# Two layers over eight graphs on one core: picked rows in tiles 10 to 15 of every batch, and their 0/1 matrices built one tile ahead

## The chip, the core and the metric

The kernel runs on one core of one Trainium2 chip. The metric is the time of one execution in device microseconds, as the median of several runs. Engines are named TensorE (PE in the profile), VectorE (DVE), ScalarE (ACT), GpSimd (POOL) and SyncE (SP, which here only issues DMAs).

## The reference

Eight graphs of 2048 nodes with 256 features are taken through two layers. The first layer gathers, for each node, its 25 lowest-numbered neighbours and takes their maximum; the second is an attention over the whole graph with a softmax down the columns. Both normalise their input first and add their result to it.

```python
def first_layer(A, X, W, b):                       # X is max(layernorm(x), 0)
    mask = A != 0
    scores = where(mask, -arange(N), -inf)
    vals, idx = top_k(scores, 25)                  # the 25 lowest node numbers
    feats = where(valid, X[idx], -inf)             # gathered rows
    agg = feats.max(axis=2)                        # and 0 too, where a node has 25 neighbours or fewer
    return relu(concat([X, agg]) @ W + b)

def second_layer(inp, adj, W, a):                  # inp is max(layernorm(x), 0)
    h = inp @ W
    e = leaky_relu((h @ a1)[:, :, None] + (h @ a2)[:, None, :], 0.4)
    att = softmax(where(adj > 0, e, -1e20), axis=1)
    return gelu(att @ h)

x = x + first_layer(adj, max(layernorm(x), 0), ...)
x = x + second_layer(max(layernorm(x), 0), adj, ...)
```

## The kernel before

A batch is one graph; it has 16 tiles of 128 nodes. The engines run 128 steps, one for each tile of each batch, and a last part for the second layer of the last batch. Step v (tile t = v mod 16 of batch b) does three things at once: it finishes the first layer of tile v, it prepares the neighbour lists of later tiles, and it does two items of the second layer of batch b - 1. Of that second layer, a batch has 16 items in a first sweep (steps 0 to 7) and reuses their stored halves in a second sweep (steps 8 to 15): VectorE and ScalarE make the values of an item (`item_value`, `item_leaky`, L939 to L976) in the first sweep only, and TensorE multiplies them by rows of h (`av`, L1277) in both.

The order of the work is written out by hand, one program for each engine, and every engine runs its own in order. Semaphores join them. What the change touches lies along this path:

- VectorE's `search` (L829) finds the 25 node numbers of a tile two tiles ahead, `top2` and `idx`, and counts `idx_ready`.
- GpSimd (L475) issues one indirect DMA for each of the 25 columns of a tile: a row of the table for every one of the 128 nodes. They go in two chunks, 13 columns into `gb[0]` and 12 into `gb[1]`, each of which exists once: a chunk of the next tile is issued when VectorE has taken the maximum of this one (`chunk_max`, L882). The first chunk's maximum of tile v + 1 stands near the end of VectorE's step v, the second chunk's opens step v + 1, and with it the tile's `hl` is whole.
- TensorE then transposes `hl` (L1350), multiplies by the layer's weights (L1354), and VectorE adds x and takes statistics (L1170 on). After `search` and `normaliser` ScalarE makes y (L669), TensorE transposes it (L1369) and multiplies by the second layer's weights.
- In tiles 1 to 15 of the first batch two of the 25 columns are not gathered but picked (`picks`, L212). TensorE spreads the two columns of node numbers over all partitions (`spread`, L1239, a matmul for each); VectorE compares them with the place of every row and so builds a 0/1 matrix of 128 x 2048 for each (`one_hot`, L895); TensorE multiplies each matrix by the 16 row tiles of the batch (`pick`, L1252; 16 matmuls, which the profile shows as 32); ScalarE copies the picked rows into free places of `gb[1]` (`copy_picks`, L607), and the second chunk's maximum waits for that copy. The matrices lie in `s1_all` and `edges`, which the second layer uses from the next batch on. The rows are those of the first batch in `h_all`.
- For later batches the code has the rows' place already: `rows_of` (L230) names `val`, SyncE has a load of the batch's table into it in step 8 (L402), and `pick` waits for it. As `picks` gives nothing there, none of it runs.
- SyncE issues all plain DMAs in order, among them the load of two tiles of x rows of the next batch (`load_xn`, L278), which in steps 6 to 13 stands near the head of the step that uses it, and the load of edge tiles for the second layer (`load_edge`, L291); ahead of the last batch's second layer, that one waits until every pick is done, since a matrix may lie in `edges`.

Of the kernel before, what the change touches and what calls it, by code (L numbers as in the profile page):

```python
# [24 lines left out]
fp32 = mybir.dt.float32  # L25
# [7 lines left out]
P = 128  # L33
# [3 lines left out]
KEEP = 25  # L37
# [32 lines left out]
def graph_layers(nc, x, adj, W0, b0, W1, a1, const_f, const_i, out):  # L70
    ctx = ExitStack()
    with ctx:
# [54 lines left out]
        cand2 = sb("cand2", [P, KEEP, WORD], fp32)  # L127
        top2 = [sb(f"top2_{u}", [P, 32], fp32) for u in range(2)]
        place = sb("place", [P, TILES], fp32)
# [82 lines left out]
        def picks(g):  # L212

            return 2 if 1 <= g < TILES else 0

# [58 lines left out]
        def _(sp):  # L274
# [70 lines left out]

            def step(b, tb, t, n, a, l, e, w, last, new, old):

# [10 lines left out]
                if old and before:  # L358
                    load_p(it - 1, 1)
                    if last and t == 15:  # L360
                        load_p(it, 0)
                if n:
                    m = (b + 1) * PAIRS + t - N_FIRST

                    sp.wait_ge(hn_stored[u], (b + 1) * 64 + (t - N_FIRST) // 2 * 16)
                    load_xn(m, xn[u][:, :, :], xn_in[u])
                if e:
# [11 lines left out]
                if l and not (b == NB - 1 and t == 15):  # L379

                    sp.wait_ge(S["cat_transposed"], v)
                    sp.wait_ge(S["stats_ready"], PAIRS + v)
                    if t == 15:
                        for k in range(2):

                            sp.wait_ge(hn_stored[k], b * 64 + 128)
                        load_l(1 - tb, b + 1, 0, 0)
                    else:
                        load_l(tb, b, t + 1, (t + 1) % 2)
                if old and not before and l:  # L390
                    store_p(it - 2, 0)
# [16 lines left out]
                if n:  # L408
                    if t == N_FIRST:

                        sp.wait_ge(maxed[1], b * TILES + 1)
                        sp.wait_ge(S["cat_transposed"], b * TILES)
                    store_hn(1 - tb, t - N_FIRST, m, u, xn[u][:, :, :])
                if t % 4 == 3 and l and not (last and t == 15):
# [14 lines left out]
            def round_(b, tb, first=False, last=False):  # L429

                for t in range(TILES):
                    step(b, tb, t, n=0 <= t - N_FIRST < PAIRS and not last, a=not (last and t >= 10),
                         l=True, e=(t == 15 and not last) or (not first and t < 7),
                         w=not first and not (b == 1 and t == 0), last=last, new=not first,
                         old=not first and not (b == 1 and t == 0))
# [69 lines left out]
        def _(act):  # L505
# [234 lines left out]
            def last_batch():  # L740
# [15 lines left out]
                for q in range(8):  # L756
# [3 lines left out]
                                         ).then_inc(bank_gelu, 1)  # L760

            round_(0, first=True)
            round_(1)
# [7 lines left out]
        def _(dve):  # L771
# [57 lines left out]
            def search(o, a, u, find_words, find_nodes):  # L829
# [23 lines left out]
                if find_nodes:  # L853
                    dve.wait_ge(order, nn)
                    nn = o.mark(V.max(top2[u][:, 0:8], nodes))
                for r in range(1, 4):
# [3 lines left out]
                    if find_nodes:  # L860
                        dve.wait_ge(order, nn)
                        nn = o.mark(V.match_replace(work, top2[u][:, 8 * r - 8:8 * r], nodes if r == 1 else work, 0.0))
                    if find_words and r < 3:
# [5 lines left out]
                    if find_nodes:  # L869
                        dve.wait_ge(order, nn)  # L870
                        nn = o.mark(V.max(top2[u][:, 8 * r:8 * r + 8], work))
                if find_words:
# [4 lines left out]
                if find_nodes:  # L877
                    dve.wait_ge(order, nn)
                    V.tensor_scalar(idx[u][:, :], top2[u][:, 0:KEEP], -1.0, float(N), ALU.mult, ALU.add
                                    ).then_inc(S["idx_ready"], 1)  # L880
# [13 lines left out]

            def one_hot(g, i):  # L895

                dve.wait_ge(S["keys_spread"], picked_before(g + 1))
                dve.wait_ge(S["picked"], picked_before(g))
                V.tensor_tensor(onehot[i].rearrange("p (m n) -> p m n", n=P),
                                spread_keys[i].unsqueeze(1).to_broadcast([P, TILES, P]),  # L900
                                place[:, :].unsqueeze(2).to_broadcast([P, TILES, P]), ALU.is_equal
                                ).then_inc(S["onehot_ready"], 1)

# [16 lines left out]
            for k in range(2):  # L920
# [9 lines left out]
                dve.wait_ge(order, n)  # L930
            V.engine_nop().then_inc(S["weights_ready"], 1)
            read_words(o, 1)
            search(o, 1, 0, True, False)
            read_words(o, 2)
            search(o, 2, 1, True, True)
            chunk_max(o, 0, 0)
            end_order(o)

# [181 lines left out]
            def step(o, b, i, u, t, n, words, nodes, l, g, new, old, fl):  # L1120
# [36 lines left out]
                if l:  # L1157
                    if n:
# [4 lines left out]
                        n3 = o.mark(V.bn_stats(bn6[:, 1, :], xn[u][:, 1, :]))  # L1163
                    if v < LAST:
                        for k in range(picks(v + 1)):
                            one_hot(v + 1, k)
                    dve.wait_ge(S["out0_done"], v + 1)
# [30 lines left out]
                if new and not sweep:  # L1198
                    item_leaky(o, it, 0)
                if v == LAST:  # L1200
                    early_leaky(1)
# [25 lines left out]
        def _(pe):  # L1227
# [11 lines left out]
            def spread(g):  # L1239

                for i in range(picks(g)):
# [3 lines left out]
                    if g >= TILES:  # L1245
                        pe.wait_ge(S["leaky_ready"], g // TILES * TILES)
                    ins = T.matmul(spread_keys[i], top2[g % 2][:, k:k + 1].to_broadcast([P, P]), ident, start=True, stop=True)
                    if i == picks(g) - 1:
# [92 lines left out]
            def step(b, i, u, t, a, l, old):  # L1341
                v = b * TILES + i * 2 + u
                it = (b - 1) * 32 + i * 4 + u * 2
                spread(v + 1)
                if l:
# [20 lines left out]
                if l:  # L1366
                    pe.wait_ge(S["y1_ready"], v + 1)
                    for k in range(2):
                        ins = T.transpose(ps_t[:, k * P:(k + 1) * P], y1[:, k * P:(k + 1) * P], ident)  # L1369
                    ins.then_inc(S["y1_transposed"], 1)  # L1370
                if picks(v + 1) > 1:
                    pick(v + 1, 1)
# [55 lines left out]
            pe.wait_ge(S["ones_ready"], 1)  # L1428
            pe.wait_ge(S["zeros_ready"], 1)
            for a in range(4):  # L1430
                transpose_signs(a, 0)
                transpose_signs(a, 1)
                make_words(a)
            pe.wait_ge(S["consts_in"], 16 * 3)
            pe.wait_ge(S["weights_in"], 16 * 4)
# [51 lines left out]
```

## Time and profile before

| | |
|---|---|
| median of 3 runs | 4229.86 us (4225.71 to 4233.76) |
| the profiled execution | 4237.53 us, of which the span in the profile is 4235.6 us |
| granted clock of TensorE, mean | 0.757 |
| busy: TensorE | 2843.2 us (67%) |
| busy: VectorE | 3413.7 us (81%) |
| busy: ScalarE | 2018.3 us (48%) |
| busy: GpSimd | 3053.6 us (72%) |
| gathers of GpSimd (L498) | 3166 and 4 more of the last tile |

A busy share is a mean over stages with different limits. Idle time of an engine stands in the page beside the group of instructions that it precedes, with what ended it; "issue" there means that the engine waited for nothing that the profile shows. The stages are told apart by the timelines of single steps.

### The profile page before, as it was taken

To read this page: it belongs to the slowest core of one execution; us is meant where nothing else is said; L and a number is where in the kernel's file an instruction comes from. 1 tells how busy PE (TensorE), PEld (TensorE's weight loads), DVE (VectorE), ACT (ScalarE), POOL (GpSimd) and SP (SyncE) were. 2 spreads that over 40 slices of the span, in tenths; PEclk is the share of its full clock that TensorE was granted. 3 is DMA by queue.
4 is the path that set the end of the run, shared out by engine and by line. 5 is a ranking of instruction groups with operands and counts; after the bars stand their busy time and mean duration, and the time that the engine had idled before them with its cause. 6 is when DMAs were issued, how large, how long until landed. Compare 5 with 4: busy or idle time off the path is not lost. (4 is left out here: it accounts for less than half of the span.)

```text
span 4235.6 us, 46406 instructions
## 1 busy us (share of the span) xinstructions
PE 2843.2 (67%) x14588; PEld 2155.5 (51%) x14588; DVE 3413.7 (81%) x7244; ACT 2018.3 (48%) x2719; POOL 3053.6 (72%) x3176
## 2 busy tenths in 40 slices
PE   4878846666666666666666666667666666666679
PEld 3666634444444454445544444445444445444458
DVE  6878789966998669986799767997689966898666
ACT  4323356533665236653366424663356632665236
POOL 5776677777777777777777777777777777777740
PEclk9988867777777777777777777767777777777779
DMA  6554566666666666666666666666666666666641
GB/s 221 162 177 151 168 192 212 215 219 221 198 214 212 222 215 205 214 226 223 203 213 205 227 220 199 213 206 223 224 210 214 215 219 209 215 221 194 188 154 49
DMA packets 411355, 856.34 MB, mean 202 GB/s; under 512 B 66851, under 2 KB 247974, under 8 KB 394726
## 3 DMA queue, kind: packets, MB, share of 16 engines
q0 software_dynamic: 152160, 415.70, 31.7%
q1 hardware_dynamic: 258950, 437.67, 30.6%
q8 instruction: 117, 1.92, 0.2%
q14 instruction: 128, 1.05, 0.1%
HBM read 710.50 MB, written 142.61 MB: 201 GB/s over the span
## 5 line engine op out<-in xcount | busy, mean ns | idle before, releaser
L498 POOL DMA_INDIRECT gb<-h_table,idx x3166 | 3048.7, 963 | 1033.6 <-issue 954.6
L1285 PE MATMUL ps_av<-hz,lk 128*128 128x256 f32 x3584 | 1070.1, 464 | 85.9 <-DVE hz L985 85.8
L892 DVE TENSOR_REDUCE hl<-gb 128x256 f32<-128x3328 f32 x127 | 734.8, 5786 | 342.6 <-DMA gb<-h_table,idx 304.0
L1285 PEld LDWEIGHTS ps_av<-hz,lk 128*128 128x128 f32 x3584 | 843.3, 242 | 306.2 <-issue 154.9
L892 DVE TENSOR_REDUCE gb<-gb 128x256 f32<-128x3328 f32 x128 | 748.4, 5847 | 4.8 <-DMA gb<-h_table,idx 4.8
L1354 PE MATMUL ps_l<-w,hcat 128*128 128x256 f32 x1016 | 455.2, 626 | 85.7 <-ACT hcat L654 85.7
L1350 PE MATMUL ps_l<-cf,hl 128*128 128x128 f32 x508 | 112.0, 361 | 573.6 <-issue 493.1
L654 ACT COPY hcat<-ps_l 128x512 f32<-128x512 f32 x127 | 74.5, 586 | 741.6 <-PE ps_l L1350 741.6
L515 ACT ACTIVATE sg<-ps_c 128x1024 bf16<-128x1024 bf16 x256 | 260.2, 1017 | 331.5 <-PE ps_c L1235 320.9
L1354 PEld LDWEIGHTS ps_l<-w,hcat 128*128 128x128 f32 x1016 | 309.5, 319 | 193.2 <-ACT hcat L654 128.5
L1350 PEld LDWEIGHTS ps_l<-cf,hl 128*128 128x128 f32 x508 | 73.0, 180 | 618.6 <-issue 618.6
L598 ACT ACTIVATE ps_n<-val,s2p 128x512 f32<-128x512 f32 x448 | 291.7, 685 | 153.8 <-DVE lk L974 153.7
L1235 PE MATMUL ps_c<-cb,sg 128*128 128x128 bf16 x2048 | 169.8, 230 | 270.6 <-ACT stage L518 240.7
L974 DVE SCALAR_TENSOR_TENSOR lk<-val,ps_n 128x512 f32<-128x512 f32 x448 | 288.5, 684 | 21.0 <-ACT ps_n L598 20.8
L1235 PEld LDWEIGHTS ps_c<-cb,sg 128*128 128x128 bf16 x2048 | 136.2, 102 | 314.5 <-issue 276.9
L948 DVE CUSTOM_DVE_ANT_0 val<-nbt,s_all 128x512 f32<-128x512 bf16 x448 | 282.9, 683 | 1.2 <-DVE s_all L1002 1.0
L1378 PE MATMUL ps_l<-w,h1t 128*128 128x257 f32 x508 | 246.9, 636 | 42.4 <-ACT h1t L679 42.4
L1170 DVE SCALAR_TENSOR_TENSOR x<-ps_l,xl 128x256 f32<-128x256 f32 x127 | 53.6, 422 | 259.4 <-PE ps_l L1355 259.1
L518 ACT ACTIVATE stage<-ps_c 128x1024 uint8<-128x1024 bf16 x256 | 260.0, 1016 | 0.0
L510 ACT ACTIVATE sg<-ad 128x2048 bf16<-128x2048 int32 x128 | 243.7, 1904 | 7.1 <-DMA ad<-in_adj 7.0
L604 ACT ACTIVATE lk<-lk,nb 128x2048 f32<-128x2048 f32 x112 | 223.6, 1997 | 5.3 <-DVE lk L974 5.3
L583 ACT ACTIVATE nbt<-edges 128x2048 bf16<-128x2048 uint8 x112 | 212.7, 1899 | 15.3 <-DVE m_p L948 15.2
(181 smaller groups left out, 4002.2 us busy)
## 6 DMA issues: line engine op xcount, KB each, us to landing
ad<-in_adj SPq DMA_DIRECT2D x128, 1024.0 KB
p_rest<-lk SPq DMA_DIRECT2D x112, 512.0 KB, 3.5
lk<-p_rest SPq DMA_DIRECT2D x112, 512.0 KB, 4.2
gb<-h_table,idx POOLq DMA_INDIRECT x3166
edges_t<-stage SPq DMA_DIRECT2D x32, 1024.0 KB
edges<-edges_t SPq DMA_DIRECT2D x64, 512.0 KB, 6.6
xl<-in_x SPq DMA_DIRECT2D x128, 128.0 KB
hl<-h_table SPq DMA_DIRECT2D x128, 128.0 KB
```

What stands on the lines that cost most here:

```text
L498: pool.indirect_dma_start(gb[c][:, s + (c > 0), :], None, table[tb], bass.IndirectOffsetOnAxis(idx[u][:, k:k + 1], 0)).then_inc(gathered[c ...
L510: nc.scalar.activation(sg[:, :], ad[u][:, :], ACT.Sign).then_inc(S["signed"], 1)
L515: nc.scalar.activation(bits[:, tiles, :], sgt.rearrange("p (m n) -> p m n", n=P), ACT.Square).then_inc(S["bits_ready"], 1)
L518: nc.scalar.activation(stage[:, tiles, col:col + P], sgt.rearrange("p (m n) -> p m n", n=P), ACT.Relu).then_inc(S["edges_ready"], 1)
L598: nc.scalar.activation(ps_n[:, k % 2 * PIECE:(k % 2 + 1) * PIECE], val[jj][:, p:p + PIECE], ACT.Relu, scale=1 - SLOPE, bias=s2p[:, bass.ds ...
L892: V.tensor_reduce(dst, gb[c][:, :, :].rearrange("p k c -> p c k"), AX.X, ALU.max).then_inc(maxed[c], 1)
L948: ins = V.tensor_tensor_reduce(out=val[jj][:, p:p + PIECE], in0=nbt[:, p:p + PIECE], in1=s1_all[:, p:p + PIECE], scale=1.0, scalar=-3e38, ...
L974: ins = V.scalar_tensor_tensor(out=q[:, p:p + PIECE], in0=val[jj][:, p:p + PIECE], scalar=SLOPE, in1=ps_n[:, k % 2 * PIECE:(k % 2 + 1) * P ...
L1235: ins = T.transpose(sgt[:, m * P:(m + 1) * P], sg[:, (half * PAIRS + m) * P:(half * PAIRS + m + 1) * P], identb)
L1285: ins = T.matmul(ps_av[:, k * C:(k + 1) * C], lk[jj][:, k * P:(k + 1) * P], hz[jj][:, :], start=False, stop=False)
L1354: T.matmul(ps_l[:, 0:C], hcat[:, k, :], w0[:, k, :], start=k == 0, stop=False)
L1378: T.matmul(ps_l[:, 0:C + 1], h1t[:, k, :], w1[:, k, :], start=k == 0, stop=k == 1)
```

## The change

`picks` gives one column in tile 0 and two in tiles 1 to 15 of the first batch, and one in tiles 10 to 15 of the others: 43 columns more are picked, and not gathered. In the later batches SyncE's load of the rows into `val` (two DMAs of 1 MB in step 8) now runs. The spread of a tile's columns moves from the head of TensorE's step to the place behind the transposes of y, one step earlier; the matrices are built at the end of VectorE's step, likewise one step earlier, where they stood in its middle. The picks keep their places in TensorE's step: the first between the two halves of the sign transposes, the second behind the transposes of y, and now behind the spread. `top2` exists once instead of twice. The load of x rows moves ahead, into the step before. In the prologue TensorE spreads and picks tile 0's column between the sign transposes of tiles 0 to 3 and spreads tile 1's behind them.

```diff
         def picks(g):
-            return 2 if 1 <= g < TILES else 0
+            if g < TILES:
+                return 2 if g else 1
+            return 1 if g % TILES >= 10 else 0
...
-                if n:
-                    m = (b + 1) * PAIRS + t - N_FIRST
-                    sp.wait_ge(hn_stored[u], (b + 1) * 64 + (t - N_FIRST) // 2 * 16)
-                    load_xn(m, xn[u][:, :, :], xn_in[u])
                 if e:
...
                         load_l(tb, b, t + 1, (t + 1) % 2)
+                if n_next:
+                    sp.wait_ge(hn_stored[1 - u], (b + 1) * 64 + (t + 1 - N_FIRST) // 2 * 16)
+                    load_xn((b + 1) * PAIRS + t + 1 - N_FIRST, xn[1 - u][:, :, :], xn_in[1 - u])
...
-            def one_hot(g, i):
-                dve.wait_ge(S["keys_spread"], picked_before(g + 1))
-                dve.wait_ge(S["picked"], picked_before(g))
-                V.tensor_tensor(onehot[i]..., ALU.is_equal).then_inc(S["onehot_ready"], 1)
+            def one_hots(g):
+                for i in range(picks(g)):
+                    dve.wait_ge(S["keys_spread"], picked_before(g + 1))
+                    dve.wait_ge(S["picked"], picked_before(g))
+                    V.tensor_tensor(onehot[i]..., ALU.is_equal).then_inc(S["onehot_ready"], 1)
...
             V.engine_nop().then_inc(S["weights_ready"], 1)
+            one_hots(0)
             read_words(o, 1)
...
             chunk_max(o, 0, 0)
+            one_hots(1)
...
-                    if v < LAST:
-                        for k in range(picks(v + 1)):
-                            one_hot(v + 1, k)
                     dve.wait_ge(S["out0_done"], v + 1)
...
                 if new and not sweep:
                     item_leaky(o, it, 0)
+                if v + 2 <= LAST:
+                    one_hots(v + 2)
...
             def step(b, i, u, t, a, l, old):
-                spread(v + 1)
                 if l:
...
                     ins.then_inc(S["y1_transposed"], 1)
+                if v + 2 <= LAST:
+                    spread(v + 2)
                 if picks(v + 1) > 1:
                     pick(v + 1, 1)
...
             for a in range(4):
-                transpose_signs(a, 0)
-                transpose_signs(a, 1)
+                if a == 1:
+                    spread(0)
+                if a == 3:
+                    pick(0, 0)
+                for half in range(2):
+                    transpose_signs(a, half)
                 make_words(a)
+            spread(1)
```

ScalarE also copies tile 0's picked rows ahead of its first step.

## Rows read from the trace of the kernel before

**Rows 1.** The page's groups: line, operation, count, busy us, mean ns, idle before, releaser.
```profile
L498 POOL DMA_INDIRECT gb<-h_table,idx x3166 | 3048.7, 963 | 1033.6 <-issue 954.6
```

**Rows 2.** Stretch of five late tiles: length, gathers' busy (count), granted clock, DMA share, GB/s.
```profile
2402.18:2559.08 156.90, 118.78 (x126) 0.73 0.67 219
```

**Rows 3.** Timeline of VectorE, batch 3, tile 14: start, duration, [idle before and what ended it].
```profile
2021.13 5.72 DVE L892 TENSOR_REDUCE hl<-gb 128x256 f32<-128x3328 f32 x1 [5.32 <-DMA gb<-h_table,idx]
```

**Rows 4.** Timeline of TensorE, the step before that.
```profile
1995.55 1.09 PE L1350 MATMUL ps_l<-cf,hl 128*128 128x128 f32 x4 [5.57 <-issue]
...
2007.99 1.01 PE L1235 MATMUL ps_c<-cb,sg 128*128 128x128 bf16 x8 [2.12 <-ACT stage L518]
2010.48 0.69 PE L1369 MATMUL ps_l<-cf,y 128*128 128x128 f32 x2 [1.48 <-ACT y L669]
```

**Rows 5.** Timeline of all engines, first batch, the step of tile 4.
```profile
180.48 5.74 DVE L892 TENSOR_REDUCE hl<-gb 128x256 f32<-128x3328 f32 x1 [4.31 <-DMA gb<-h_table,idx]
...
180.74 0.61 PE L1247 MATMUL ps_n<-cf,top 128*128 128x128 f32 x4
...
186.32 1.08 PE L1350 MATMUL ps_l<-cf,hl 128*128 128x128 f32 x4 [4.98 <-DVE hl L892]
186.47 2.28 DVE L899 TENSOR_TENSOR s_all<-ps_n,place 128x2048 f32<-128x2048 f32 x1
...
193.01 7.14 PE L1261 MATMUL ps_n<-h_all,s_all 128*128 128x256 f32 x32
...
200.35 5.89 DVE L892 TENSOR_REDUCE gb<-gb 128x256 f32<-128x3328 f32 x1
...
201.40 7.09 PE L1261 MATMUL ps_n<-h_all,edges 128*128 128x256 f32 x32
...
209.20 5.80 DVE L892 TENSOR_REDUCE hl<-gb 128x256 f32<-128x3328 f32 x1 [2.95 <-ACT gb L611]
```

**Rows 6.** Stretches of the first batch: length, busy of each engine, granted clock, DMA.
```profile
64.21:489.77 425.56, 349.06 (x1953) 282.54 (x1954) 340.83 (x578) 128.67 (x207) 306.02 (x323) 0.87 0.52 164
...
186.32:192.56 6.24, 5.56 (x15) 3.65 (x15) 4.63 (x3) 2.39 (x2) 4.74 (x5) 0.54 0.53 156
193.01:208.49 15.48, 14.96 (x84) 12.87 (x82) 13.01 (x35) 4.92 (x8) 11.26 (x13) 1.00 0.51 164
```

**Rows 7.** Waits of VectorE, 64.21 to 489.77: us in total, times, longest.
```profile
DVE hl L892 <- ACT gb L611: 31.8, 10, 4.1
DVE bn L1162 <- DMA xn<-in_x: 26.8, 7, 6.9
```

**Rows 8.** Timeline of TensorE: second pick of tile 5's step, first of tile 10's.
```profile
229.22 7.09 PE L1261 MATMUL ps_n<-h_all,edges 128*128 128x256 f32 x32
...
375.93 9.07 PE L1261 MATMUL ps_n<-h_all,s_all 128*128 128x256 f32 x32
```

**Rows 9.** Timeline of VectorE and TensorE in the prologue.
```profile
37.27 0.42 DVE L827 TENSOR_TENSOR wv<-ps_c,wb 128x256 f32<-128x256 f32 x1 [5.88 <-ACT wb L523]
...
49.07 1.03 PE L1235 MATMUL ps_c<-cb,sg 128*128 128x128 bf16 x8 [2.27 <-ACT sg L510]
...
56.63 1.20 PE L1247 MATMUL ps_n<-cf,top 128*128 128x128 f32 x4
...
64.21 5.72 DVE L892 TENSOR_REDUCE hl<-gb 128x256 f32<-128x3328 f32 x1 [5.00 <-DMA gb<-h_table,idx]
```

**Rows 10.** Timeline, batch 3, steps 8 and 9; last, a DMA issue, KB, us to landing.
```profile
1860.30 0.32 SPq L338 DMA_DIRECT2D p_rest<-lk  x1
...
1879.71 0.61 PE L1235 MATMUL ps_c<-cb,sg 128*128 128x128 bf16 x8
...
xo<-x_rows SPq DMA_DIRECT2D x15, 1024.0 KB, 7.7
```

**Rows 11.** Timeline of step 126, TensorE and SyncE.
```profile
4071.87 5.97 PE L1285 MATMUL ps_av<-hz,lk 128*128 128x256 f32 x16
...
4078.82 0.98 SPq L293 DMA_DIRECT2D edges<-edges_t  x2
```

More of the change, by code:

```diff
@@ L127, in graph_layers @@
         cand2 = sb("cand2", [P, KEEP, WORD], fp32)
-        top2 = [sb(f"top2_{u}", [P, 32], fp32) for u in range(2)]
+        top2 = sb("top2", [P, 32], fp32)
         place = sb("place", [P, TILES], fp32)
@@ L344, in load_p, with step @@
                 sp.dma_start(lk[jj][:, 0:HALF], p_rest[i % 32 - 16]).then_inc(p_in[jj], 16)
-            def step(b, tb, t, n, a, l, e, w, last, new, old):
+            def step(b, tb, t, n, n_next, a, l, e, w, last, new, old):
                 v = b * TILES + t
@@ L412, in step @@
                         sp.wait_ge(S["cat_transposed"], b * TILES)
-                    store_hn(1 - tb, t - N_FIRST, m, u, xn[u][:, :, :])
+                    store_hn(1 - tb, t - N_FIRST, (b + 1) * PAIRS + t - N_FIRST, u, xn[u][:, :, :])
                 if t % 4 == 3 and l and not (last and t == 15):
@@ L431, in round_ @@
                 for t in range(TILES):
-                    step(b, tb, t, n=0 <= t - N_FIRST < PAIRS and not last, a=not (last and t >= 10),
+                    step(b, tb, t, n=0 <= t - N_FIRST < PAIRS and not last,
+                         n_next=0 <= t + 1 - N_FIRST < PAIRS and not last, a=not (last and t >= 10),
                          l=True, e=(t == 15 and not last) or (not first and t < 7),
@@ L760, in last_batch @@
                                          ).then_inc(bank_gelu, 1)
+            if picks(0):
+                copy_picks(0)
             round_(0, first=True)
@@ L854, in search @@
                     dve.wait_ge(order, nn)
-                    nn = o.mark(V.max(top2[u][:, 0:8], nodes))
+                    nn = o.mark(V.max(top2[:, 0:8], nodes))
                 for r in range(1, 4):
@@ L861, in search @@
                         dve.wait_ge(order, nn)
-                        nn = o.mark(V.match_replace(work, top2[u][:, 8 * r - 8:8 * r], nodes if r == 1 else work, 0.0))
+                        nn = o.mark(V.match_replace(work, top2[:, 8 * r - 8:8 * r], nodes if r == 1 else work, 0.0))
                     if find_words and r < 3:
@@ L870, in search @@
                         dve.wait_ge(order, nn)
-                        nn = o.mark(V.max(top2[u][:, 8 * r:8 * r + 8], work))
+                        nn = o.mark(V.max(top2[:, 8 * r:8 * r + 8], work))
                 if find_words:
@@ L878, in search @@
                     dve.wait_ge(order, nn)
-                    V.tensor_scalar(idx[u][:, :], top2[u][:, 0:KEEP], -1.0, float(N), ALU.mult, ALU.add
+                    V.tensor_scalar(idx[u][:, :], top2[:, 0:KEEP], -1.0, float(N), ALU.mult, ALU.add
                                     ).then_inc(S["idx_ready"], 1)
@@ L892, in chunk_max @@
                 V.tensor_reduce(dst, gb[c][:, :, :].rearrange("p k c -> p c k"), AX.X, ALU.max).then_inc(maxed[c], 1)
-            def one_hot(g, i):
-                dve.wait_ge(S["keys_spread"], picked_before(g + 1))
-                dve.wait_ge(S["picked"], picked_before(g))
[L899 to L902, printed above, removed]
+            def one_hots(g):
+                for i in range(picks(g)):
+                    dve.wait_ge(S["keys_spread"], picked_before(g + 1))
+                    dve.wait_ge(S["picked"], picked_before(g))
+                    V.tensor_tensor(onehot[i].rearrange("p (m n) -> p m n", n=P),
+                                    spread_keys[i].unsqueeze(1).to_broadcast([P, TILES, P]),
+                                    place[:, :].unsqueeze(2).to_broadcast([P, TILES, P]), ALU.is_equal
+                                    ).then_inc(S["onehot_ready"], 1)
             o = Order(order)
@@ L1246, in spread @@
                         pe.wait_ge(S["leaky_ready"], g // TILES * TILES)
-                    ins = T.matmul(spread_keys[i], top2[g % 2][:, k:k + 1].to_broadcast([P, P]), ident, start=True, stop=True)
+                    ins = T.matmul(spread_keys[i], top2[:, k:k + 1].to_broadcast([P, P]), ident, start=True, stop=True)
                     if i == picks(g) - 1:
@@ L1429, in _ @@
             pe.wait_ge(S["zeros_ready"], 1)
+            pe.wait_ge(S["consts_in"], 16 * 3)
             for a in range(4):
-                transpose_signs(a, 0)
-                transpose_signs(a, 1)
+                if a == 1:
[4 more added lines that the diff above has]
+                    transpose_signs(a, half)
                 make_words(a)
-            pe.wait_ge(S["consts_in"], 16 * 3)
+            spread(1)
             pe.wait_ge(S["weights_in"], 16 * 4)
```

## The prediction

> **What bounds the kernel now.** I read the page first, then the gathers alone, then the waits and the timelines of one step of each kind. By the busy shares of the table above VectorE leads GpSimd; the reader is to see that the gathers' group on GpSimd carries 954.6 us of "issue" idle besides its 3048.7 busy, that is, some 4003 of 4235.6 us in which GpSimd issues one gather after another and waits for nobody [rows 1]. Five tiles of a later batch show it bare: 156.90 us for 125 gathers (the row's 126th is the one cut by the window's end), 1.255 us each [rows 2]. In the same place VectorE is idle 5.32 us ahead of the second maximum, until a gather lands [rows 3], and TensorE 5.57 us ahead of its transposes [rows 4]. So in tiles 10 to 15 of a later batch a gather less is worth 1.255 us.
>
> The first batch is another matter. Its steps 0 to 13 take 425.56 us [rows 6], 30.40 each, while 23 gathers take 23 x 1.255 = 28.9. There the wait of the second maximum is mostly ended by ScalarE's copy of the picked rows (31.8 us in 10 waits), and 26.8 us go to seven waits for the x rows of the next batch [rows 7]. The loop that closes there, in the step of tile 4, is: maximum, transposes, layer product, pick, y transposes, second pick, copy, next maximum [rows 5].
>
> **First batch, the step.** Both matrices of a tile are now built at the end of VectorE's step, for the tile after next, and each build waits until all picks of the tile before are done, since the two buffers exist once. TensorE ends those picks with the second one, after the y transposes of the same step. Take the step of tile 4, with time 0 at the start of its second maximum (180.48). The second pick ends at 201.40 + 7.09 = 208.49, that is 28.01. The keys' spread moves ahead of it, 0.61 [rows 5], so 28.6. VectorE has ended its first-chunk maximum at 25.8 (200.35 + 5.89) and stands. Then two builds: one takes 2.28 as a row, and two back to back 4.5 (a row's duration overlaps its neighbour by 0.1). With 0.1 to notice the pick, the next maximum starts at 33.2. Queued behind the waiting build on VectorE is just that maximum, and for it wait TensorE's transposes and, through its buffer, GpSimd's second chunk of the next tile. ScalarE's copy (0.6) falls beside the builds. In the middle of the step the builds leave a place that cost nothing: from 186.47 they lay beside TensorE's transposes and product, which end at 192.6 [rows 5, 6]. The x rows' loads, now issued a step ahead, end the 26.8 us of waits [rows 7]; that is inside 33.2, since the step of tile 4 has no such wait. So 14 x (33.2 - 30.4) = +39.2 us. GpSimd, at 28.9, is not what is late.
>
> This takes the clock of that step: product at a granted 0.54, picks at 1.00, that is nearly all at 1.2 GHz and all at 2.4 GHz [rows 6]. TensorE stood 4.98 us before those transposes; afterwards it will stand longer, since the maximum starts 4.6 after the last pick instead of 0.7 (208.49 to 209.20). Bounds: a step at the higher clock throughout, as that of tile 5 (second maximum at 209.20, second pick ends 236.31, 27.1), gives 27.1 + 0.6 + 4.6 = 32.3, +26.6 in all; a first pick of 9.07 as in the step of tile 10 instead of 7.14 [rows 5, 8] gives 35.1, +65.8. I take the row with the longest idle time before it, tile 4's.
>
> Beside the rows, the Trainium skill ("TensorE: Matmul & The Clock Gate", section "HAM oscillation — how this bites in real kernels") says that a matmul loop which stands for data between tiles falls back to the lower clock at every tile. By that rule the longer wait would cost the first picks their speed, the sum's upper bound; the trace bears it out for the product (0.54) and not for the picks behind it (1.00).
>
> **Prologue.** Tile 0 gets one pick, put ahead of the sign transposes of tile 3, at 46.8. TensorE comes from the lower clock, so the pick takes about 9.1 us (9.07 is the nearest row [rows 8]); the transposes start at 55.9 instead of 49.07, 6.8 later, and all that follows on TensorE up to the spread of tile 1 with them: that ends near 64.6 instead of 57.83 (56.63 + 1.20) [rows 9]. VectorE reaches its two builds for tile 1 earlier than that and stands for the spread; they end near 69.0 at most, and the second maximum, which started at 64.21 [rows 9], starts then. A part of the spread may run at the higher clock behind the pick, so I take +4.2. At least nothing, at most 6. The build for tile 0 itself (2.28) falls into the 5.88 us in which VectorE waits for the words of tile 1 [rows 9], and costs nothing; without that cover it would cost its 2.28.
>
> **Later batches.** 42 gathers go, 6 a batch; 41 of them lie before the last tile's maximum. VectorE's build (2.28) fits into its 5.32 of idle [rows 3]. TensorE gets 32 matmul instructions of a pick, 7.1 at the higher clock, and 0.3 of a spread; it now stands 2.12 and 1.48 between there and the y transposes and 5.57 before the next transposes [rows 4], 9.2 together, against 7.4 plus the 1.25 by which the step shortens. So -41 x 1.255 = -51.5. If that cover is gone (picks of 9.07), about 1.5 us of each step go back, and the term is near zero; I keep half, -26, as its weaker end.
>
> For each of these batches SyncE also loads 2 MB of the normalised rows, issued behind the p store of step 8 (1860.30); the leaky step that the load waits for lies ahead of that store, so it waits no further. Two transfers of the kind of xo's 1 MB (7.7 us to land) would be there by 1876, and the first pick comes after the signs at 1879.71 [rows 10]: no wait. Behind them in SyncE's queue stand the store of the normalised x rows and, in step 9, the next load of x rows, which is needed a step later. The gathers share the DMA engines with it. Those are busy 0.67 of the time [rows 2], so a third is free for the 2 MB; I take zero, and as bounds zero and 2 us a batch, 14 (an eighth of the two transfers' 15.4 us; no row of the kernel before shows such a load beside a step 9).
>
> The x rows' earlier loads bring nothing here: VectorE's waits for them lie in the steps that GpSimd bounds.
>
> **End.** In the last batch the edge tiles of the first two groups are loaded when tile 127 has been picked. TensorE's step 126 runs its first product over p until 4077.84, and the edges were issued at 4078.82 [rows 11]; the pick (7.1) comes between, so the edges leave near 4085, and the masks, the first values and the last chunk's maximum behind them shift: +6.2. From nothing to 7.4.
>
> **Sum.** 4.2 + 39.2 - 51.5 + 6.2 = -1.9. From the profiled execution's 4237.5 us that is 4235.6; it lies 7.7 above the median of the runs, 4229.9, so 4228.
>
> **Rivals.**
> 1. The lower clock reaches the first batch's picks. For it: the step of tile 10, after 3.7 us of idle, has a first pick of 9.07 [rows 8]. Against: tile 4's, after 4.98. The place is TensorE between product and y transposes; from the first pick's 7.14 it needs 0.75 us more in each of the 14 steps to be slower by over 0.2% (14 x 0.75 = 10.5 against 8.5 + 1.9). At 35.1 us a step the time is 4228 + 26.6 = 4255: slower.
> 2. The first batch runs at the higher clock throughout (32.3) and the end hides the pick: -12.6 - 6, 4209: faster. For it: the fast steps, such as tile 5's; against: TensorE's wait before the transposes grows from there.
> 3. The late picks don't pay in full: TensorE's cover of 9.2 fails or the 2 MB hold up gathers. Half of the gain and 4 us of DMA: 4228 + 26 + 4 = 4258. For it: the margin of TensorE is only half a microsecond. Against: TensorE that stands less has more of 2.4 GHz.
> 4. The wait for the picks before the build is not last, say because the first chunk's maximum ends after the picks, and the first batch keeps 30.4 and the prologue its time: the change then only sheds gathers, 4228 - 39 - 4 = 4185. Against: 25.8 stands against 28.6 in each step.
>
> **How the numbers follow.** Forecast 0.42, rival 1 0.20, rival 2 0.20, rival 3 0.10, rival 4 0.08. About 0.2%, 8.5 us, is what a measurement can tell from no change: the forecast is "same" (0.42), rivals 2 and 4 faster (0.28), rivals 1 and 3 slower (0.30). The likeliest case alone spans 4221 to 4238. The range reaches to rivals 2 and 1: 4207 to 4257; outside stay rival 4 and the far end of rival 3.
>
> **What would show it.** In the timeline of the first batch: builds directly ahead of the second maximum, their wait ended by TensorE's pick, step length 33 (30.4: rival 4; 35: rival 1), no wait for x rows. In tiles 10 to 15 of later batches: 24 gathers without a gap, 30.1 us a tile. At the end: edges issued after the last pick. The prediction is wrong if the first batch doesn't grow by 30 to 55 us, or the late tiles don't shrink by 1.25 each.

## The result, and the profile after

The changed kernel is slower: 4268.61 us median (4261.68 to 4283.20) against 4231.68 (4225.71 to 4233.76) of the kernel before, measured beside it, a ratio of 1.0094 with a 95% interval of 1.0064 to 1.0124. That is 37 us, where the forecast was no change; the time lies above the range. The profiled execution of the changed kernel took 4261.68 us (span 4259.8). It was the shortest of its runs, and that of before (4237.53) was longer than all its timed ones, so the two traces differ by 24.2 us only.

The page's group of the gathers shows that the change does what it says (columns as in [rows 1]):

```profile
L500 POOL DMA_INDIRECT gb<-h_table,idx x3124 | 2994.4, 959 | 1111.2 <-issue 952.0
```

42 gathers of this group are gone (the 43rd is the last tile's) and 54.3 us of busy time with them, but GpSimd's idle time has grown by 77.6 us and its "issue" part not at all: it waits for others more than before.

To see where, take the start of each tile's second maximum from VectorE's timeline and compare it with that of before. In us later than before:

| | tile 0 of batch 0 | tile 14 | tile 0 of batch 1 | tile 14 of the last batch | end of the span |
|---|---|---|---|---|---|
| changed kernel | +4.5 | +58.4 | +57.9 | +23.2 | +24.2 |

So the prologue cost 4.5, the first batch 53.9, the later batches gave 35.2 back and the end cost 1.0.

**Prologue.** Timeline of VectorE and TensorE; columns start, duration, instruction, idle time before it and what ended it:

```profile
63.09 1.20 PE L1253 MATMUL ps_n<-cf,top 128*128 128x128 f32 x4
64.33 2.29 DVE L904 TENSOR_TENSOR s_all<-ps_n,place 128x2048 f32<-128x2048 f32 x1 [4.70 <-PE ps_n L1253]
66.54 2.28 DVE L904 TENSOR_TENSOR edges<-ps_n,place 128x2048 f32<-128x2048 f32 x1
68.73 5.72 DVE L896 TENSOR_REDUCE hl<-gb 128x256 f32<-128x3328 f32 x1
```

**First batch.** The timeline of one step, from a second maximum to the next; it answers [rows 5]:

```profile
411.60 5.71 DVE L896 TENSOR_REDUCE hl<-gb 128x256 f32<-128x3328 f32 x1
417.42 1.08 PE L1355 MATMUL ps_l<-cf,hl 128*128 128x128 f32 x4 [7.83 <-DVE hl L896]
...
422.89 1.21 PE L1360 MATMUL ps_l<-bias,ones 1*128 1x256 f32 x2
...
424.87 8.31 PE L1267 MATMUL ps_n<-h_all,s_all 128*128 128x256 f32 x32
...
433.69 0.61 PE L1253 MATMUL ps_n<-cf,top 128*128 128x128 f32 x4
434.13 7.09 PE L1267 MATMUL ps_n<-h_all,edges 128*128 128x256 f32 x32
...
441.33 2.29 DVE L904 TENSOR_TENSOR s_all<-ps_n,place 128x2048 f32<-128x2048 f32 x1 [3.41 <-PE ps_n L1267]
...
443.54 2.28 DVE L904 TENSOR_TENSOR edges<-ps_n,place 128x2048 f32<-128x2048 f32 x1
445.74 5.71 DVE L896 TENSOR_REDUCE hl<-gb 128x256 f32<-128x3328 f32 x1
```

The builds stand directly ahead of the second maximum, and their wait is ended by TensorE's pick. The step is 445.74 - 411.60 = 34.14 long. TensorE is idle 7.83 us ahead of the transposes, where it was 4.98. Its clock behind that wait is in the stretches of the same step (columns as in [rows 6]: length, busy of PE, PEld, DVE, ACT, POOL, granted clock, DMA share, GB/s): transposes and product, first pick, second pick.

```profile
417.42:424.10 6.68, 6.00 (x15) 3.78 (x16) 0.88 (x3) 2.39 (x2) 5.16 (x6) 0.50 0.59 175
424.86:433.17 8.31, 8.31 (x37) 7.04 (x36) 8.12 (x36) 2.83 (x5) 6.48 (x7) 0.86 0.52 165
434.13:441.22 7.09, 7.09 (x41) 6.13 (x40) 3.79 (x1) 1.74 (x3) 1.95 (x3) 1.00 0.11 33
```

0.50 is 1.2 GHz all the way. The first pick begins there and takes 8.31 us; the second, at 2.4 GHz, takes 7.09. VectorE's waits from the first second maximum to that of tile 14 (us in total, times, longest) answer [rows 7]; those for the copy, the gathers and the x rows are gone. The wait for TensorE's product has grown (9.3 us before), as the builds no longer fill it, and one for the second pick has come:

```profile
DVE x L1174 <- PE ps_l L1360: 85.8, 14, 6.7
DVE s_all L904 <- PE ps_n L1267: 49.6, 14, 4.3
```

**Later batches.** From tile 13 on each tile takes about what was forecast. In batch 4 (stretch of tiles 13 to 15):

```profile
2504.60:2594.80 90.20, 76.29 (x444) 62.05 (x443) 66.33 (x128) 29.07 (x49) 68.27 (x72) 0.87 0.69 223
```

72 gathers in 90.20 us are 1.253 each [rows 2], and 30.07 a tile. Tile 9 is another matter, here in batch 3: the load of rows, and the second maximum that follows.

```profile
1905.14 1.48 SPq L406 DMA_DIRECT2D val<-h_table  x2
...
1912.77 5.72 DVE L896 TENSOR_REDUCE hl<-gb 128x256 f32<-128x3328 f32 x1 [4.02 <-DMA gb<-h_table,idx]
1918.60 1.09 PE L1355 MATMUL ps_l<-cf,hl 128*128 128x128 f32 x4 [5.81 <-issue]
...
1924.07 1.22 PE L1360 MATMUL ps_l<-bias,ones 1*128 1x256 f32 x2
```

The load's two DMAs land 9.9 us after their issue in the median:

```profile
val<-h_table SPq DMA_DIRECT2D x2, 1024.0 KB, 9.9
```

and the DMA share is 0.99 to 1.06 meanwhile; behind the wait TensorE's granted clock is 0.51:

```profile
1905.00:1915.00 10.00, 7.72 (x28) 5.80 (x28) 5.94 (x5) 1.81 (x6) 7.56 (x9) 0.82 0.99 308
1910.00:1920.00 10.00, 3.88 (x17) 2.28 (x15) 6.98 (x5) 0.28 (x1) 7.57 (x9) 0.77 1.06 371
1915.00:1930.00 15.00, 10.73 (x25) 6.85 (x26) 9.35 (x26) 7.24 (x7) 11.35 (x13) 0.51 0.69 233
```

**End.** The edges leave right behind the last pick, as forecast:

```profile
4097.74 7.07 PE L1267 MATMUL ps_n<-val,s_all 128*128 128x256 f32 x32
...
4104.90 0.88 SPq L295 DMA_DIRECT2D edges<-edges_t  x2
```

### The profile page after: what moved, and what is told of

It is laid out like the page before. It is cut to its first block and busy times, and to the rows that moved or that the text cites. A ratio compares the mean times of both kernels' runs of the same rounds, so it can differ in the third digit from the quotient of the medians.

```text
span 4259.8 us, 49601 instructions
## 1 busy us (share of the span) xinstructions
PE 3023.4 (71%) x16050; PEld 2345.4 (55%) x16050; DVE 3508.9 (82%) x7287; ACT 2034.3 (48%) x2762; POOL 2998.1 (70%) x3133
## 3 DMA queue, kind: packets, MB, share of 16 engines
q14 instruction: 130, 1.06, 0.1%
## 5 line engine op out<-in xcount | busy, mean ns | idle before, releaser
L500 POOL DMA_INDIRECT gb<-h_table,idx x3124 | 2994.4, 959 | 1111.2 <-issue 952.0
L1291 PE MATMUL ps_av<-hz,lk 128*128 128x256 f32 x3584 | 1025.9, 450 | 79.7 <-DVE hz L992 79.6
L1291 PEld LDWEIGHTS ps_av<-hz,lk 128*128 128x128 f32 x3584 | 810.4, 232 | 283.7 <-issue 145.6
L1359 PE MATMUL ps_l<-w,hcat 128*128 128x256 f32 x1016 | 430.4, 596 | 85.7 <-ACT hcat L656 85.7
L1359 PEld LDWEIGHTS ps_l<-w,hcat 128*128 128x128 f32 x1016 | 291.0, 300 | 187.6 <-ACT hcat L656 127.9
L1267 PE MATMUL ps_n<-val,s_all 128*128 128x256 f32 x1344 | 299.1, 381 | 0.0
L1267 PEld LDWEIGHTS ps_n<-val,s_all 128*128 128x128 f32 x1344 | 252.3, 190 | 32.7
L1385 PE MATMUL ps_l<-w,h1t 128*128 128x257 f32 x508 | 216.0, 567 | 42.0 <-ACT h1t L681 42.0
```

The lines of the kernel that those rows point to most:

```text
L500: pool.indirect_dma_start(gb[c][:, s + (c > 0), :], None, table[tb], bass.IndirectOffsetOnAxis(idx[u][:, k:k + 1], 0)).then_inc(gathered[c ...
L1267: ins = T.matmul(picked_rows[i], onehot[i][:, m * P:(m + 1) * P], rows_of(b, m), start=m == 0, stop=m == TILES - 1)
L1291: ins = T.matmul(ps_av[:, k * C:(k + 1) * C], lk[jj][:, k * P:(k + 1) * P], hz[jj][:, :], start=False, stop=False)
L1359: T.matmul(ps_l[:, 0:C], hcat[:, k, :], w0[:, k, :], start=k == 0, stop=False)
```

## The experiments

The theory: the first batch is lengthened by the two builds behind the picks, and more than forecast because TensorE falls to the lower clock in the longer wait; the late picks pay, and the 2 MB take a part back. The rivals: the builds' place alone does it whatever the clock, or the late picks are what failed.

### The first batch alone, and the late picks alone

The first kernel has no picks in later batches:

```diff
-            return 1 if g % TILES >= 10 else 0
+            return 0
```

> The changed kernel without the picks of tiles 10 to 15 of the later batches (and so without their load of rows); the first batch as changed. Theory (the first batch's loop is longer by the two builds, the later picks give back less than they could): the first batch keeps its 34.1 us steps, the second maximum of tile 16 starts 58 us later than in the kernel before, and the time is 58 to 65 us above it, some 4292. Rival (the first batch is longer, but most of that is hidden behind GpSimd's gathers of the later batches): under 30 us above. Rival (the later picks themselves are the loss): within 10 us of the kernel before.

Measured: 4278.14 us against 4222.3 of before, ratio 1.0128 (1.0111 to 1.0145). That is 54 to 56 us, a little under the 58 to 65 expected; both rivals fall. Tile 14's second maximum is 57.0 later than before, 53.1 of it since tile 0. Against the changed kernel (1.0094, and 1.0090 below) the late picks with their load and the end bring only 14 to 16 us by the ratios.

The second keeps the late picks and the early loads of x rows and puts the first batch back: no pick in tile 0, builds in the middle of the step, spread at the head.

```diff
-                return 2 if g else 1
+                return 2 if g else 0
...
+                    if v + 1 < TILES:
+                        one_hots(v + 1)
                     dve.wait_ge(S["out0_done"], v + 1)
...
-                if v + 2 <= LAST:
+                if TILES <= v + 2 <= LAST:
                     one_hots(v + 2)
...
```

> The first batch as in the kernel before (builds in mid step, spread at the head of the step, tile 0 without a pick), the later batches as changed, the x rows loaded ahead as changed. Theory: the later picks pay, at 1.25 us for each of 41 less about 3 us a batch for the rows' load, so 25 to 35 us below the kernel before, plus up to 15 from the first batch's waits for x rows: 4185 to 4205. Rival (the later picks don't pay, TensorE or the rows' load takes all of it): 4225 to 4235.

Measured: 4185.71 us, ratio 0.9907 (0.9890 to 0.9923), 36.6 us faster than before. Tile 14 is 15.9 earlier than before, which the late picks can't do; the loads of x rows were left to explain it (below). What the change loses against the kernel before is thus the first batch's, wholly; the run takes back its builds, its spread and tile 0's pick together, so it does not tell these apart.

### TensorE kept busy in the first batch

The changed kernel with 28 matmuls of no use at the end of TensorE's steps 0 to 12, where it stands for the next maximum:

```diff
+                if b == 0 and t < 13:
+                    for k in range(28):
+                        T.matmul(ps_av[:, 0:512], identb, cb[:, 0:512], start=True, stop=True)
```

> The changed kernel with 28 matmuls of constants (128x512, bf16) into an unused bank at the end of TensorE's steps 0 to 12 of the first batch, where it stands; their result is not used. Theory (the 0.9 us a step that the forecast missed is the clock: the product at 1.2 GHz, the first pick 8.3 instead of 7.1): the product then runs at 2.4 GHz, the first pick takes 7.1, the steps 32.4 to 32.7 instead of 34.1, 19 us less than the changed kernel: 4249. Rival (the step's length is set by VectorE's chain alone): unchanged steps of 34.1.

Measured: 4221.15 us, ratio 1.000 (0.9987 to 1.0013). Work that computes nothing makes the changed kernel some 40 us faster, twice what the theory expected, and the rival falls: TensorE's time is part of the step. Timeline of a step:

```profile
377.45 6.21 PE L1391 MATMUL ps_av<-cb 128*128 128x512 bf16 x28
379.63 5.81 DVE L896 TENSOR_REDUCE hl<-gb 128x256 f32<-128x3328 f32 x1
...
385.54 0.63 PE L1355 MATMUL ps_l<-cf,hl 128*128 128x128 f32 x4 [1.88 <-issue]
388.77 0.69 PE L1360 MATMUL ps_l<-bias,ones 1*128 1x256 f32 x2
...
389.85 7.14 PE L1267 MATMUL ps_n<-h_all,s_all 128*128 128x256 f32 x32
...
408.29 2.28 DVE L904 TENSOR_TENSOR edges<-ps_n,place 128x2048 f32<-128x2048 f32 x1
```

and the stretch of its transposes and product, at 1.00 where it was 0.50:

```profile
385.54:389.46 3.92, 3.25 (x16) 2.19 (x16) 0.89 (x3) 2.40 (x2) 2.91 (x4) 1.00 0.38 112
```

The first pick begins 10.22 us after the maximum (389.85 - 379.63) instead of 13.27 (424.87 - 411.60), and takes 7.14 instead of 8.31: 4.2 us. From tile 3 to tile 13 a step is 30.8 long instead of 34.15. From the end of the last pick to the next maximum it is still 4.51 us in the mean, the builds and the wait for them, as without the useless matmuls. What these change is that the last pick ends 3.2 us earlier (table below). That doesn't show that the change had lost this time: the kernel before runs its product at a low clock too (0.54 [rows 6]), and no run kept its TensorE busy.

### The late picks without their load

The changed kernel with the 2 MB load cut to one row of each half, so that the late picks multiply rows that were not loaded and the output is not the reference's:

```diff
-                        sp.dma_start(val[half][:, :].rearrange("p (k c) -> p k c", c=C),
-                                     table[tb][half * HALF:(half + 1) * HALF, :].rearrange("(k p) c -> p k c", p=P)
+                        sp.dma_start(val[half][0:1, 0:C], table[tb][half * HALF:half * HALF + 1, :]
```

> The changed kernel with the load of 2 MB of rows in step 8 cut to one row of each half, so that the picks of later batches multiply what lies in val. Theory (the 2 MB hold up the gathers' landing in step 9 and the slow TensorE steps behind): tile 9's second maximum waits 2 us for its gathers instead of 4 to 6, GpSimd no longer waits for the first chunk's maximum of tile 10, and 3 us a batch come back, 20 in all: 4245 to 4250. Rival (TensorE's picks cost the late tiles, not the DMAs): within 5 us of the changed kernel, with GpSimd's waits in tile 11 unchanged.

Measured: 4251.83 us, ratio 1.0061 (1.0044 to 1.0078). The last tile 14 comes 15.4 us earlier than in the changed kernel's trace, and 10.3 earlier than in its second one; 20 were expected. Tile 9 of batch 3, and the DMA share there:

```profile
1909.99 5.82 DVE L895 TENSOR_REDUCE hl<-gb 128x256 f32<-128x3328 f32 x1 [0.37 <-DMA gb<-h_table,idx]
```

```profile
1905.00:1915.00 10.00, 7.87 (x37) 5.91 (x33) 9.60 (x5) 2.69 (x8) 7.56 (x9) 0.78 0.68 204
1910.00:1920.00 10.00, 7.01 (x27) 4.87 (x26) 7.06 (x5) 3.90 (x5) 7.56 (x9) 0.81 0.73 237
```

A wait of 0.37 instead of 4.02, a share of 0.73 instead of 1.06: the load holds up the gathers. Over the seven batches tile 9 waits 0 to 1.7 us without the load; with it 3.3 to 6.0 in the changed kernel's first trace, 0.2 to 5.7 in the second. GpSimd's waits in tile 11 (below) are still there, as the rival said, so the load is not all that the late tiles lose.

### On one chip: the change again, x rows alone, and the load split

Four kernels side by side. The changed kernel again:

> The changed kernel once more, beside the variants on the same chip. Both theories: 0.6 to 1.2% slower than the kernel before, the second maximum of tile 14 some 58 us later than before, that of tile 126 some 23 to 28 later.

Measured: 4260.26 us against 4224.2, ratio 1.0090 (1.0072 to 1.0108); tile 14 56.8 later, the last 18.1, less than the 23 to 28 expected.

The kernel before with the loads of x rows moved ahead, and nothing else:

> The kernel before, with the one edit that the loads of x rows are issued a step earlier. Theory: the 26.8 us that VectorE waits for x rows in the first batch lie on its loop and go, the second maximum of tile 14 starts 12 to 18 us earlier, the time is 12 to 18 us less (ratio 0.996 to 0.997). Rival: those waits stand in front of what the gathers or the copy would bound anyway, and the lead at tile 14 of the kernel with the late picks alone came from elsewhere: tile 14 within 4 us of before, ratio 0.999 to 1.001.

Measured: 4204.65 us, ratio 0.9957 (0.9942 to 0.9971), 19.6 us less, slightly more than expected. Tile 14 is 15.3 us earlier; from tile 3 to tile 13 a step takes 29.4 instead of 30.8. VectorE's waits in the first batch:

```profile
DVE hl L892 <- ACT gb L611: 46.7, 13, 4.5
DVE x L1170 <- PE ps_l L1355: 14.6, 13, 1.7
DVE hl L892 <- DMA gb<-h_table,idx: 10.0, 2, 5.0
```

No wait for x rows is left; a part of the 26.8 us has turned into more waiting for the copy (46.7 for 31.8 [rows 7]).

The late picks alone, with the first half of the rows' load some 20 us earlier in SyncE's order (it waits for the last leaky step but one) and the second where both were:

```diff
                 if old and not before and l:
                     store_p(it - 2, 0)
+                if new and t == 8 and picks_before((b + 1) * TILES) > picks_before(b * TILES):
+                    load_rows(b, tb, 0)
...
+                    load_rows(b, tb, 1)
```

> The late picks alone, first batch as before, x rows ahead, and of the batch's 2 MB of rows the first MB is issued some 20 us earlier, in front of step 8's load of p, the second where it was. Theory: what the load takes back is a pile-up behind the two DMAs (gathers that land 3 to 6 us late in tile 9); with half of it earlier the wait of tile 9 falls below 2.5 us and 1 to 1.5 us a batch come back, 7 to 10 us against the late picks alone (ratio 0.988 to 0.990). Rival: the bytes cost what they cost wherever they lie, the wait goes to tile 8 in part: within 3 us of the late picks alone (0.991).

> The late picks alone with the first batch as before and x rows ahead, once more as the measure for the split load: 0.990 to 0.992 of the kernel before. Set against the kernel with nothing but x rows ahead it gives what the late picks are worth with their load: theory 17 to 25 us, 2.4 to 3.6 a batch; rival (picks pay in full, 1.255 each): 50.

Measured: split 4189.80 us, ratio 0.9928 (0.9908 to 0.9947); unsplit 4192.87, ratio 0.9927 (0.9910 to 0.9945). The same, against the theory: in the split kernel tile 9's second maximum still waits 5.68, 6.01 and 1.21 us in batches 1 to 3 (3.15, 1.73, 3.53 unsplit), over all seven batches 4.8 in the mean, 2.8 unsplit. So half the load 20 us earlier does not shorten the wait. The rival had the time right, but none of the wait went to tile 8, which waits 0.15 us at most; whether the bytes cost the same at every other place is not shown. Against the kernel with x rows alone the late picks bring 11.8 us by the medians and 23.0 at the last tile 14 by the traces, where 17 to 25 were expected; in the earlier set the ratios put it at 21 (0.9907 against 0.9957).

### A second loss of the late picks

With late picks GpSimd also stands still ahead of one gather of tile 11, in batches 2 and 6, here in the changed kernel's second trace:

```profile
3460.41 0.95 POOL L500 DMA_INDIRECT gb<-h_table,idx  x1 [0.30 <-issue]
3466.79 0.94 POOL L500 DMA_INDIRECT gb<-h_table,idx  x1 [5.43 <-issue]
```

```profile
3455.00:3466.00 11.00, 10.88 (x54) 9.08 (x55) 8.00 (x37) 4.51 (x7) 4.83 (x6) 1.00 1.02 340
```

The profile names nothing that it waits for. The DMA share is 1.02 there; without late picks no gather waits so. These two places are not the only ones: in some traces it also stands over 2 us in tile 3 of batches 2 or 6, tile 12 of 3 or 7 and tile 13 of 4, at the same gathers each time. All such stalls are 14.5 us in the changed kernel's first trace, 9.6 in its second, and 13.7 in the kernel without the load. Since the gather has the same number in every run, its own code was a rival, and 60 empty instructions ahead of the first gather shift that:

```diff
+            for _ in range(60):
+                pool.engine_nop()
```

> The late picks alone (first batch as before, x rows ahead) with 60 empty instructions ahead of GpSimd's first gather, in the time in which it waits for the table anyway. In every run with late picks GpSimd stands 2.3 to 5.5 us ahead of gathers 1051 and 2627 (one more where tile 0 has no pick), in tile 11 of batches 2 and 6, with nothing in the profile that it waits for. Theory: that place comes from the plain transfers of steps 10 and 11, with a DMA share near 1: the stall stays at tile 11 of batches 2 and 6, the time at 0.991 to 0.993 of the kernel before. Rival: it comes from a place in GpSimd's own code: the stall moves some gathers ahead or vanishes, and with it up to 9 us (0.990 to 0.991).

Measured: 4201.05 us against 4222.84, ratio 0.9942 (0.9923 to 0.9962), a little more than either side expected. The stall stands at the same gather:

```profile
3407.44 0.94 POOL L502 DMA_INDIRECT gb<-h_table,idx  x1 [0.30 <-issue]
3412.86 0.94 POOL L502 DMA_INDIRECT gb<-h_table,idx  x1 [4.48 <-issue]
```

with a DMA share of 1.04:

```profile
3402.00:3413.00 11.00, 10.54 (x53) 8.75 (x54) 7.97 (x38) 4.56 (x6) 5.00 (x7) 1.00 1.04 349
```

That speaks against the code. It does not show the crowd of transfers to be the cause: over other such stalls the share is low (0.27 in 3.68 us of the unsplit late picks, tile 12 of batch 7; 0.20 in 2.38 us of the kept-busy kernel, tile 11 of batch 2), and at 1.06 in tile 9 above GpSimd goes on issuing. What it waits for, and why at these gathers, stays open.

## Why the prediction was wrong

Two terms of the sum were mis-sized: the step of the first batch, by 14.7 us, and the late picks, by 28 to 40. In the late picks' term the load was put at 0, and GpSimd's stalls stood nowhere. From the forecast's 4228 the first miss alone leads to 4243, the second to 4256 to 4268, the upper edge of the range and beyond. The range took the rivals one at a time; rivals 1 and 3 both came true in part.

**The views of before** were read rightly for the later batches, where GpSimd's 1.255 us a gather bounds tiles 10 to 15, and for the loop of the first batch over VectorE and TensorE. The step that was taken to stand for this loop was not a typical one.

**Prologue**: +4.2 forecast; +3.6 to +5.2 in the five traces with that prologue.

**First batch, the step: mis-sized.** The order is the one forecast, builds ahead of the second maximum behind the last pick, 4.6 us from pick to maximum forecast and 4.52 found (445.74 - 441.22). But the last pick ends at 29.6 instead of 28.6: the first one begins 0.7 later and takes 8.31 instead of 7.14, and 0.9 of that comes back, as only 0.95 us lie between the two picks, spread included, where 1.25 lay without it. So 34.14 instead of 33.2 a step, 53.9 instead of 39.2, 14.7 us too little.

The failing step was to let tile 4's step stand for all fourteen. It was taken because it had the longest idle time ahead of it, but its first pick is one of only five that took 7.14 in the kernel before; the other nine took 8.6 to 9.4, all after less idle time (3.65 to 3.96 us). In the changed kernel all fourteen took 8.3 to 9.0. And the sum subtracted the mean of all steps, 30.40, in which the nine long picks lie, from a length built on a short one. Means over the steps of tiles 0 to 13, in us, the last pick's end counted from the step's second maximum:

| | transposes and product | first pick | last pick ends | from there to the next maximum | step |
|---|---|---|---|---|---|
| kernel before | 6.11 | 8.31 | 29.55 | 0.85 | 30.40 |
| x rows alone | 6.00 | 8.13 | 28.57 | 0.75 | 29.32 |
| changed kernel | 6.69 | 8.41 | 29.73 | 4.51 | 34.24 |
| the same, kept busy in all but tile 0's step | 4.12 | 7.26 | 26.55 | 4.51 | 31.06 |

Of the 3.84 us that a step grew, 3.66 are the builds between the last pick and the maximum and 0.18 the pick's later end; against x rows alone it is 3.76 and 1.16. So the place of the builds makes most of the loss, the rival of the theory above, and TensorE's lower clock little: the kernel before had paid for that already. Rival 1 named the clock with a chance of 0.20; its 35.1 took a whole first pick of 9.07, and the truth lies between.

The Trainium skill ("TensorE: Matmul & The Clock Gate", section "HAM oscillation — how this bites in real kernels") speaks of a loop that falls back at every tile; the trace agrees for transposes, product and the beginning of the pick (0.50, 0.86), not for the second pick (1.00). Its advice there is to order the loop so that the array stays warm; the useless matmuls serve the same end by another means, and they gave 40 us.

**The lower bound was wrong as well.** It went by tile 5's step as one at the higher clock throughout (32.3), but only its picks were fast: its transposes and product took 5.4 us. With TensorE kept busy they take 3.92, and the step is 30.8 from tile 3 on. No row of before had both fast, and the sum could have halved the product's time for a granted clock of 0.54.

**Later batches.** By thirds of the second half of a batch, in us from second maximum to second maximum, mean over the batches (x rows alone and first batch alone stand for "no late picks"):

| | tiles 9, 10 | 11, 12 | 13 to 16 |
|---|---|---|---|
| without late picks (two kernels) | 60.4 | 62.2 | 125.3 |
| changed kernel (two traces) | 62.6 | 60.1 | 121.7 |
| the same without the load | 59.3 | 61.0 | 121.5 |
| change forecast | -1.25 | -2.5 | -3.8 |
| change found | +2.2 | -2.1 | -3.6 |

(Tile 16 is tile 0 of the next batch, with 25 gathers.) A gather less is worth 1.255 us: without the load, and in the four batches without a stall, the second half of a batch is 7.2 us shorter than without late picks, where six gathers make 7.5. So TensorE's cover held, and rival 3's first half fell. Its second half held: the forecast put the load at 0, with 14 us as the far end. It costs 3.3 us a batch where it lies (62.6 for 59.3), a part of which comes back in the next two tiles, and 10 to 15 on the whole, near that far end. The share of 0.67 [rows 2] was a mean over five tiles, and a mean says nothing about the stretch into which the load falls. GpSimd's stalls, 9.6 to 14.5 us a trace, are in no term and no rival; those in tile 11 show in the second halves of batches 2 and 6 (246.0 and 248.2 in the changed kernel, 241.7 to 244.8 in the other four). In sum -51.5 was forecast, and the late picks brought -12 to -23: -16 to -23 at the last tile 14 by the traces (changed kernel against first batch alone, late picks against x rows alone), -12 to -21 by the times. Load and stalls make up most of what is missing; the rest was not traced.

The 35.2 of the two traces is more than that. The trace of before was longer than its other runs: the first halves of its later batches, where there are no late picks, take 1831.7 us, in the two kernels without late picks 1817.5 and 1817.1 (1823.8 and 1820.7 in the changed kernel; of the 7 us more in the first, 4 are GpSimd's stall in tile 3 of batch 6). These two also load x rows earlier, so whether all of that is the trace's own is not shown. The forecast took 7.7 off for the median.

**x rows**: in the first batch the earlier loads are worth 15 us where the builds lie beside TensorE's work; the changed kernel was not run without them. That they bring nothing in later batches is neither shown nor contradicted: of the 19.6 us by the medians 4 are left for these, which is within the interval.

**End**: +6.2 forecast, +1.0 found. TensorE's product ahead of the last pick took 3.7 us instead of 5.97 [rows 11]. A shorter wait is not the reason: ahead of that step's transposes TensorE stood 7.86 us before, 4.92 and 8.52 in the two traces of the changed kernel, and the product took 3.72 in both. The edges left 22.3 us after tile 126's maximum instead of 19.4, and less than that reached the end.

**Sum**: 4237.5 + 4.5 + 53.9 - 35.2 + 1.0 = 4261.7, the profiled execution of the changed kernel. "The first batch grows by 30 to 55" held and "the late tiles shrink by 1.25 each" did not in tiles 9 and 10.

The faster version lies in the parts: x rows ahead and late picks, with the first batch as it was, 0.9907 and 0.9927 of before in two sets of runs.

## What to carry to other kernels

Work that is moved out of an engine's idle time to the end of a serial chain costs its whole duration in every turn: two builds of 2.28 us, free before, put 3.7 us more into each step. A step that is to stand for many is first set beside the others: one with a first pick of 7.14 stood for fourteen of which nine took 8.6 to 9.4. A wait of TensorE in such a chain can be filled. Misses add up, so a range has to cover two rivals that hold at once. A transfer is sized against the DMA share of the 10 us into which it falls, not against the mean of the stage. And an edit that a change carries along, as the early load of x rows here, can be worth more than the change: try the parts one by one.

## What the runs showed of the hardware

28 matmuls that compute nothing, 6.21 us in a wait of TensorE, shortened each step by 3.3 us: transposes and product went from a granted 0.50 to 1.00. The length of a wait alone did not tell the clock behind it: in the kernel before, the first picks of tile 5's step, 7.14, and of tile 10's, 9.07, both came after 3.7 us of idle time. GpSimd, which issues a gather every 1.25 us otherwise, stood up to 5.5 us without a named cause at a few gathers, the same in every trace with late picks, with DMA shares from 0.20 to 1.07 over the stall. Splitting a 2 MB load over two places 20 us apart changed nothing in the time.
